# Reordering the head of an eight-core sequence-mixing and BitNet feed-forward kernel: bias rows, gamma and beta, and the first loads

### What is the reference?

```python
xn = layernorm(x, gamma, beta)                       # 1e-5, over 1024 features
proj = (xn @ W_in + b_in).reshape(B, T, 3, 1024)     # v, x1, x2
y = proj[:, :, 0].T
for i, kern in enumerate((k0, k1)):                  # 128 taps each, causal
    y = fft_conv(y, kern, T) * proj[:, :, i + 1].T
x = layernorm(x + x + (y.T @ W_out + b_out))         # the block adds x, the layer adds x again
h = bitlinear(x, norm1_w, w1)                        # rmsnorm, int8 activations, ternary weights
h = act_scale * square(relu(h)) + act_bias
x = layernorm(x + bitlinear(h, norm2_w, w2))
```

### Which lines change?

Bias inputs become bf16, and their matmuls too; they are issued one row at a time between the tiles, where the first all came before tile 0. `take_xnT` multiplies by gamma while it copies out of PSUM, and GpSimd adds beta in one operation on the whole tile. `normalise(0)` comes ahead of the first bias row on VectorE. The small loads move to ScalarE's queue and the bias loads to GpSimd's, ahead of W_in. SyncE issues x 0 to 2, then waits until the first third of W_in has landed (`win_in[0]`) before it issues x 3 to 8 and the filters. Transposes, projections, filters, and the adds of `bo` to x (`xadd`) take new places in the order.

```diff
@@ -92,6 +92,7 @@
...
     ones_sq = A("ones_sq", [128, 128], F32)
+    ones_row = A("ones_row", [1, 128], BF16)
     trig = A("trig", [128, 7 * 128], BF16)
@@ -129,7 +130,6 @@
...
     x1_b = A("x1b", [128, D], BF16)
-    o_y1 = ar.cur
     y1 = [A(f"y1_{i}", [128, D], BF16) for i in range(3)]
@@ -152,9 +152,8 @@
...
     kT = [A(f"kT{i}", [128, D], F32) for i in range(2)]
-    row_in = A("row_in", [1, OPROJ], F32)
-    ar.cur = o_y1
-    orow_in = A("orow_in", [1, D], F32)
+    row_in = A("row_in", [1, OPROJ], BF16)
+    orow_in = A("orow_in", [1, D], BF16)
 
@@ -287,11 +286,10 @@
...
 
-    ring = [("row", g) for g in range(4)] + [("t1", 0), ("t1", 1), ("t1", 2), ("v", 0), ("t1", 3),
-                                             ("v", 1), ("t1", 4), ("v", 2)]
-    ring += [("filt", 0), ("filt", 1), ("t1", 5), ("v", 3), ("t1", 6), ("v", 4), ("filt", 2),
-             ("filt", 3), ("t1", 7)]
-    ring += [("v", j) for j in range(5, LEAD)]
+    ring = [("row", 0), ("t1", 0), ("t1", 1), ("v", 0), ("t1", 2), ("v", 1), ("row", 1), ("t1", 3),
+            ("v", 2), ("row", 2), ("t1", 4), ("v", 3), ("row", 3), ("t1", 5), ("v", 4),
+            ("filt", 0), ("filt", 1), ("t1", 6), ("v", 5), ("t1", 7), ("v", 6), ("filt", 2),
+            ("filt", 3), ("v", 7)]
     for i in range(1, NALL):
@@ -367,16 +365,16 @@
...
 
-        def rows():
-            e.wait_ge(ones_set, 1)
-            e.wait_ge(row_ld, 32)
-            for g in range(4):
-                i = pair("row", g)
-                for h in range(2):
-                    src = row_in[:, g * D + h * 512:g * D + (h + 1) * 512] if g < 3 else \
-                        orow_in[:, h * 512:(h + 1) * 512]
-                    mm = e.matmul(half(i, h), ones_sq[0:1, :], src, start=True, stop=True)
-                mm.then_inc(row_mm, 1)
+        def row(g):
+            i = pair("row", g)
+            if g == 0:
+                e.wait_ge(ones_set, 2)
+                e.wait_ge(row_ld, 32)
+            for h in range(2):
+                src = row_in[:, g * D + h * 512:g * D + (h + 1) * 512] if g < 3 else \
+                    orow_in[:, h * 512:(h + 1) * 512]
+                mm = e.matmul(half(i, h), ones_row[:], src, start=True, stop=True)
+            mm.then_inc(row_mm, 1)
 
@@ -543,22 +541,28 @@
...
 
-        rows()
-        for j in range(3):
-            turn_xn(j)
-        for j in range(3):
-            proj_v(j)
-            if j < 2:
-                turn_xn(j + 3)
+        row(0)
+        turn_xn(0)
+        turn_xn(1)
+        proj_v(0)
+        turn_xn(2)
+        proj_v(1)
+        row(1)
+        turn_xn(3)
+        proj_v(2)
+        row(2)
+        turn_xn(4)
+        proj_v(3)
+        row(3)
+        turn_xn(5)
+        proj_v(4)
         filters(0)
-        turn_xn(5)
-        proj_v(3)
         turn_xn(6)
-        proj_v(4)
+        proj_v(5)
+        turn_xn(7)
+        proj_v(6)
         filters(1)
-        turn_xn(7)
-        for j in range(5, LEAD):
-            proj_v(j)
+        proj_v(7)
         for i in range(1, NALL):
@@ -625,12 +629,10 @@
...
 
-        def rows():
-            for g in range(3):
-                e.tensor_scalar(brow[g][:], ps[slot["row", g]][:], 1.0, None, OP.mult)._wait_ge(
-                    row_mm, g + 1).then_inc(row_set, 1)
-            e.tensor_scalar(bo[:], ps[slot["row", 3]][:], 0.5, None, OP.mult)._wait_ge(
-                row_mm, 4).then_inc(row_set, 1)
+        def row(g):
+            dst, scale = (brow[g], 1.0) if g < 3 else (bo, 0.5)
+            e.tensor_scalar(dst[:], ps[slot["row", g]][:], scale, None, OP.mult)._wait_ge(
+                row_mm, g + 1).then_inc(row_set, 1)
 
@@ -652,25 +654,29 @@
...
         def take_xnT(j):
-            e.tensor_scalar(xnT_b(j)[:], psT[slot["t1", j]][:, 0:D], 1.0, None, OP.mult)._wait_ge(
-                xn_turn, j + 1).then_inc(xnTh_set, 1)
+            if j == 0:
+                e.wait_ge(small_in, 80)
+            e.tensor_tensor(xnT_b(j)[:].rearrange("p (c r) -> p c r", c=8),
+                            psT[slot["t1", j]][:, 0:D].rearrange("p (c r) -> p c r", c=8),
+                            gamma_s[:].unsqueeze(2).to_broadcast([128, 8, 128]),
+                            OP.mult)._wait_ge(xn_turn, j + 1).then_inc(xnTh_set, 1)
 
...
             if j == 0:
-                e.wait_ge(row_set, 4)
+                e.wait_ge(row_set, 1)
             e.tensor_tensor(v_b(j)[:], ps[slot["v", j]][:], brow[0][:], OP.add)._wait_ge(
...
             if j < NHALO:
-                if j == 0:
-                    e.wait_ge(small_in, 80)
                 e.tensor_scalar(v_b(j)[:], v_b(j)[:], hm_s[:, j:j + 1], None, OP.mult)._wait_ge(
...
                 e.wait_ge(y1_set, j - 1)
+            if j == 1:
+                e.wait_ge(row_set, 4)
             e.tensor_tensor(x1_b[:], ps[slot["x1", j]][:], brow[1][:], OP.add)._wait_ge(
@@ -830,33 +836,37 @@
...
 
-        rows()
         normalise(0)
+        row(0)
         normalise(1)
         take_xnT(0)
-        normalise(2)
         tables()
         take_xnT(1)
+        normalise(2)
+        eval_v(0)
+        take_xnT(2)
         normalise(3)
-        take_xnT(2)
-        eval_v(0)
+        eval_v(1)
+        row(1)
+        take_xnT(3)
         normalise(4)
-        take_xnT(3)
-        eval_v(1)
+        eval_v(2)
+        row(2)
+        take_xnT(4)
         normalise(5)
-        take_xnT(4)
-        eval_v(2)
+        eval_v(3)
+        row(3)
+        take_xnT(5)
+        normalise(6)
+        eval_v(4)
         filters(0)
-        normalise(6)
-        take_xnT(5)
-        eval_v(3)
+        take_xnT(6)
         normalise(7)
-        take_xnT(6)
-        eval_v(4)
+        eval_v(5)
+        take_xnT(7)
+        eval_v(6)
         filters(1)
-        take_xnT(7)
-        for j in range(5, LEAD):
-            eval_v(j)
+        eval_v(7)
         for i in range(1, NALL):
@@ -1057,6 +1067,12 @@
...
 
+        e.dma_start(out=gamma_s[:], in_=gamma_t).then_inc(small_in, 16)
+        e.dma_start(out=beta_s[:], in_=beta_t).then_inc(small_in, 16)
+        e.dma_start(out=ident[:], in_=phase_d[:, 768:896]).then_inc(ident_in, 16)
+        e.dma_start(out=hm_s[:], in_=hm).then_inc(small_in, 16)
+        e.dma_start(out=asab[:, 0:1], in_=as_i[0, :].partition_broadcast(128)).then_inc(small_in, 16)
+        e.dma_start(out=asab[:, 1:2], in_=ab_i[0, :].partition_broadcast(128)).then_inc(small_in, 16)
         table(sin_set)
@@ -1154,13 +1170,15 @@
...
     def gpsimd_program(e):
+        e.dma_start(out=row_in[:], in_=b_in).then_inc(row_ld, 16)
+        e.dma_start(out=orow_in[:], in_=b_out).then_inc(row_ld, 16)
+        e.memset(ones_row[:], 1.0).then_inc(ones_set, 1)
+        e.memset(ones_sq[:], 1.0).then_inc(ones_set, 1)
         for g in range(3):
...
                     win_in[g], 16)
-            if g == 0:
-                e.memset(ones_sq[:], 1.0).then_inc(ones_set, 1)
 
@@ -1173,9 +1191,14 @@
...
 
-        def gamma_beta(j):
+        def beta_head(j):
             if j == 0:
                 e.wait_ge(small_in, 80)
+            s = xnT_b(j)[:].rearrange("p (c r) -> p c r", c=8)
+            e.tensor_tensor(s, s, beta_s[:].unsqueeze(2).to_broadcast([128, 8, 128]),
+                            OP.add)._wait_ge(*xnT_ready(j)).then_inc(xg_set, 1)
+
+        def gamma_beta(j):
             e.wait_ge(*xnT_ready(j))
@@ -1221,13 +1244,13 @@
...
         for j in range(LEAD):
-            gamma_beta(j)
-            if j >= 4:
-                xadd(j - 2)
+            beta_head(j)
         e.wait_ge(filt_mm, 4)
...
                         in_=W_out[c * 128:(c + 1) * 128, :]).then_inc(wo_in, 16)
+        for j in range(NHALO, 6):
+            xadd(j)
         for i in range(3, NALL):
@@ -1317,23 +1340,17 @@
...
         e.dma_start(out=phase[:], in_=phase_d[:, 0:768]).then_inc(phase_in, 16)
-        xload(0)
-        e.dma_start(out=row_in[:], in_=b_in).then_inc(row_ld, 16)
-        e.dma_start(out=orow_in[:], in_=b_out).then_inc(row_ld, 16)
-        e.dma_start(out=ident[:], in_=phase_d[:, 768:896]).then_inc(ident_in, 16)
-        xload(1)
-        e.dma_start(out=gamma_s[:], in_=gamma_t).then_inc(small_in, 16)
-        e.dma_start(out=beta_s[:], in_=beta_t).then_inc(small_in, 16)
-        e.dma_start(out=hm_s[:], in_=hm).then_inc(small_in, 16)
-        e.dma_start(out=asab[:, 0:1], in_=as_i[0, :].partition_broadcast(128)).then_inc(small_in, 16)
-        e.dma_start(out=asab[:, 1:2], in_=ab_i[0, :].partition_broadcast(128)).then_inc(small_in, 16)
-        xload(2)
+        for j in range(3):
+            xload(j)
+        e.wait_ge(win_in[0], 128)
         xload(3)
+        xload(4)
         kT_load(0)
-        xload(4)
+        xload(5)
+        xload(6)
         kT_load(1)
-        for j in range(5, 9):
-            xload(j)
+        xload(7)
+        xload(8)
         e.wait_ge(filt_mm, 4)
```

### What did one profiled run look like?

The page is one execution under the profiler, slowest core; times in us unless marked ns, Lnnn a source line. Parts: engine busy times, 40 slices in busy tenths (PEclk is TensorE's granted clock), DMA queues, the critical chain, the costliest instruction groups (busy, mean ns, idle before and its releaser), DMA issues.

```text
span 963.7 us, 13377 instructions; the slowest of 8 cores (951.8 to 963.7 us)
## 1 busy us (share of the span) xinstructions
PE 886.3 (92%) x4596; PEld 422.1 (44%) x4596; DVE 676.5 (70%) x848; ACT 594.0 (62%) x939; POOL 323.3 (34%) x369
## 2 busy tenths in 40 slices
PE   5799999999999999765649999999999999999996
PEld 2344444444444444322224444444444444444453
DVE  1568887776667777937546878778787777877763
ACT  4523368766666665437554677666776667766663
POOL 5693004333356666469561111111112111121110
PEclk9989999999899999978778999999999999999999
DMA  9989467667645657553430000000000000000001
GB/s 167 247 163 252 143 191 213 225 218 233 195 126 183 190 171 239 124 195 121 144 119 12 23 33 34 22 24 23 33 34 17 28 22 34 34 14 32 22 23 44
DMA packets 34197, 105.19 MB, mean 109 GB/s; under 512 B 4562, under 2 KB 4690, under 8 KB 34003
## 3 DMA queue, kind: packets, MB, share of 16 engines
q1 hardware_dynamic: 29236, 94.64, 31.2%
q0 software_dynamic: 4896, 9.70, 6.3%
HBM read 101.44 MB, written 12.58 MB: 118 GB/s over the span
## 4 chain that ended last, share of the span: by engine, by line
PE 52%; ACT 17%; issue 10%; POOL 7%; DMA 6%; DVE 6%; SPq 2%; ACTq 0%; POOLq 0%; DVEq 0%
PE ps L395 13%; PE ps L540 13%; PE ps L519 11%; PE ps L483 4%; PE ps L494 4%; ACT sqj L1037 4%; ACT xq2T L978 3%; DMA xr<-x_own 3%; DMA stg<-w_t 3%; PE ps L402 2%; PE ps L461 2%; PE ps L462 2%; ACT wq L992 2%; POOL stg L1220 2%; ACT r1s L1026 2%
## 5 line engine op out<-in xcount | busy, mean ns | idle before, releaser
L519 PE MATMUL ps<-wq,xq1T 128*128 128x512 fp8e4 x1024 | 232.3, 383 | 6.6 <-ACT xq1T L972 6.6
L1207 POOL TENSOR_SCALAR t2f<-r1s,asab 128x1024 f32<-128x1024 f32 x64 | 79.0, 1234 | 368.2 <-ACT r1s L1032 368.2
L519 PEld LDWEIGHTS ps<-wq,xq1T 128*128 128x128 bf16 x1024 | 100.3, 99 | 125.8 <-issue 11.4
L395 PE MATMUL ps<-Wg,xnT 128*128 128x512 bf16 x624 | 143.7, 385 | 2.4 <-ACT xnT L957 2.4
L789 DVE TENSOR_TENSOR t2f<-t2f,nw2r 128x1024 f32<-128x1024 f32 x64 | 80.9, 1264 | 88.8 <-ACT sqj L1037 88.8
L1026 ACT ACTIVATE r1s<-ps,ch 128x1024 f32<-128x1024 f32 x64 | 71.3, 1113 | 88.4 <-PE ps L519 88.4
L540 PE MATMUL ps<-wq2a,xq2T 128*128 128x512 fp8e4 x512 | 115.7, 379 | 0.6 <-ACT xq2T L978 0.6
L540 PE MATMUL ps<-wq2b,xq2T 128*128 128x512 fp8e4 x512 | 115.4, 384 | 0.0
L395 PEld LDWEIGHTS ps<-Wg,xnT 128*128 128x128 bf16 x624 | 61.2, 99 | 75.9 <-issue 13.2
L986 ACT ACTIVATE stg<-stg 128x1024 f32<-128x1024 f32 x64 | 66.8, 1045 | 29.5 <-DMA stg<-w_t 29.2
L791 DVE TENSOR_REDUCE am<-t2f 128x1 f32<-128x1024 f32 x64 | 78.1, 1220 | 2.2
(11 more groups left out here) (127 smaller groups left out, 1326.1 us busy)
## 6 DMA issues: line engine op xcount, KB each, us to landing
stg<-w_t SPq DMA_DIRECT2D x128, 512.0 KB, 6.4
out<-outb SPq DMA_DIRECT2D x16, 512.0 KB, 2.6
xr<-x_own SPq DMA_DIRECT2D x15, 512.0 KB, 5.3
Wg<-W_in POOLq DMA_DIRECT2D x24, 256.0 KB, 29.5
sc_xp<-xpo SPq DMA_DIRECT2D x16, 256.0 KB, 7.5
xp<-sc_xp SPq DMA_DIRECT2D x16, 256.0 KB, 2.6
Wo<-W_out POOLq DMA_DIRECT2D x8, 256.0 KB, 19.0
xrh<-x_halo SPq DMA_DIRECT2D x2, 512.0 KB, 9.0
```

The lines of the kernel that those rows point to most:

```text
L395: mm = e.matmul(half(i, h), xnT_b(j)[:, c * 128:(c + 1) * 128], Wg[g][:, c * D + h * 512:c * D + (h + 1) * 512], start=(c == 0), stop=(c = ...
L519: mm = e.matmul(half(i, h), xq1T[t % 2][:, dc * 128:(dc + 1) * 128], wq1[:, o:o + 512], start=(dc == 0), stop=(dc == 7))
L1207: e.tensor_scalar(t2f[c][:], r1s[c % 2][:], asab[:, 0:1], asab[:, 1:2], OP.mult, OP.add)._wait_ge(relu2_set, u + 1).then_inc(h_set, 1)
```

### How fast was the old version?

| what | value |
|---|---|
| time before, median of 3 | 962.24 us (961.51 to 962.62) |
| profiled execution, its own time | 965.28 us |
| span of its slowest core (3) | 963.7 us |
| spans of the 8 cores | 951.8 to 963.7 us |
| TensorE matmuls busy | 886.3 us, 92% |
| VectorE, ScalarE, GpSimd busy | 676.5, 594.0, 323.3 us |
| TensorE busy, 0 to 10, 10 to 20, 20 to 30, 30 to 40 us | 0.24, 10.00, 5.61, 7.80 us |
| TensorE busy, 40 to 50, 50 to 60, 60 to 70 us | 9.40, 9.23, 10.00 us |
| granted TensorE clock, 40 to 50, 50 to 60, 60 to 70, 70 to 80 us | 0.99, 0.81, 0.91, 1.00 |
| DMA share, 0 to 10 us, then each 10 us to 60, then 60 to 70 us | 0.77, 1.09, 1.05, 1.05, 1.05, 1.07, 0.45 |

### What happened to the run time?

Change in run time: -0.23%.

The changed kernel takes 960.42 us in the median where the kernel before, in the same rounds, takes 962.18 us. The ratio is 0.9977 with a 95% interval from 0.9969 to 0.9986, so the change gains some 2.2 us and not the 9 us that were forecast. The median holds a few disturbed executions, which the ratio leaves out.

A forecast was written before the change was run, and what follows sets the result against it. TensorE was taken to set the end: tile 0 about 11 us sooner, some 2 us given back, so the loop 8 to 10 us earlier, less perhaps 1 us in the weight stage; 962.2 - 9 = 953 us, range 946 to 960.

The forecast's parts named there:

- Where the path was: TensorE sets the end; behind the head it is dense, so nearly all of the loop's 8 to 10 us reaches the end.
- The landing of W_in: Head: tile 0's third of W_in lands at 20 to 22 us, not about 24, with x 3 to 8 held back.
- The bias rows: Bias matmuls on TensorE lie ahead of 26 us, where it would wait anyway; shortening them alone is worth little.
- What was given back: Head behind the first projection: tiles go at 4 to 4.8 us and lose some 2 us in all.
- Gamma and beta: Head: gamma in VectorE's copy takes about 1.2 us for 0.68; beta in one GpSimd pass some 2.1 for 3.7.
- The strongest way to the other side: Head: x 3 to 8 share engines with W_in's other pieces, tile 7's x some 15 us later, 965 us; slower: chance 0.06.

### Why was the prediction wrong?

The main cause: the loop behind the head starts only 2.6 us earlier (73.7 to 71.1 us, medians of the cores), and the end follows it with 2.2 us. The prediction had tile 0 start 11 us sooner, since its third of W_in would land at 20 to 22 us, and took off 2 us that the tiles behind it give back. The first projection did come 7.4 us earlier, at 24.5 us, but not 11 us, since that third lands no sooner than before (at 24.3 us, before at 23.1 us); and 4.8 us of the 7.4 were given back between the first projection and the loop.

**Where the path was, right.** TensorE's work behind the head sets the end. Over eight kernels that differ in the head alone, the loop's start and the end moved together: the loop 6.2 us later than before gave a ratio of 1.0073 (7.0 us), 2.6 us earlier gave 0.9977 (2.2 us), and 8.1 us earlier gave 0.9921 (7.6 us). The prediction's "nearly all of it reaches the end" holds.

**The landing of W_in, wrong.** The prediction put it at 20 to 22 us, because x 3 to 8 would no longer compete. They had hardly competed before. In the kernel before, SyncE's small loads stood ahead of x 2 to 8 in its queue (x of tile 2 was issued at 7.5 us, and at 2.5 us once they were moved), and from 8 to 20 us W_in moved 1.53 MB at 85% of the engines' time; after, it moved 1.59 MB at 86% (the slowest cores). Its slowest piece took 17.7 us from issue to landing before and 17.6 us after (medians of the cores). The bias loads that the change puts ahead of W_in on GpSimd put off its first issue from 1.6 to 3.0 us, which the prediction's sum did not have. Moving the small loads to another queue took that accidental order away, and the new wait puts the same order back on purpose: with the wait removed, W_in moved 0.78 MB in that stretch, the first projection started at 36.6 us, and the ratio was 1.0073. So the wait is needed, but it buys what was there already. No run puts the small loads alone back on SyncE; that they kept the order is read from these traces. With half of that third left out, and x 3 to 8 so let go sooner, the first projection started at 19.3 us and the ratio was 0.9921 (7.6 us of the 9 forecast): an earlier landing is worth what the prediction said, but the wait did not bring one.

**The bias rows, wrong.** The prediction called the shortening of their matmuls worth little, as TensorE would wait anyway. But the rows stood ahead of the first transpose on TensorE and of the first normalisation on VectorE, and tile 0 has a copy and beta still to go. With the rows put back into the changed kernel, in fp32 and up front, the first projection started at 30.5 us where W_in had landed at 24.7 us; the loop started at 73.3 us, and the ratio was 0.9997. Of the 7.4 us at the first projection 6 hang on the rows. In the kernel before, on the profiled core, the fourth row ended on VectorE at 25.0 us, and gamma and beta of tile 0 on GpSimd at 31.26 us:
```profile
23.79 1.23 DVE L632 TENSOR_SCALAR bo<-ps 128x1024 bf16<-128x1024 f32 x1 [2.19 <-PE ps L378]
...
27.81 3.45 POOL L1182 TENSOR_SCALAR xnTh<-xnTh,gamma_s,beta_s 128x128 bf16<-128x128 bf16 x8 [13.24 <-DVE xnTh L655]
...
32.20 1.01 PE L402 MATMUL ps<-ident,xn 128*128 128x128 bf16 x8 [4.46 <-DVE xn L651]
```
So the transpose of tile 2 (32.20 us), on which the prediction laid the wait, was only the last of two late things; without it the first projection could have started some 1.7 us sooner.

**What was given back, mis-sized.** The prediction had tiles go at 4 to 4.8 us behind the first projection and lose some 2 us in all; the loss was 4.8 us. TensorE's timeline on core 0 before the change, from the first projection on (start us, us, idle before):
```profile
31.99 4.73 PE L395 MATMUL ps<-Wg,xnTh 128*128 128x512 bf16 x16
...
40.90 0.61 PE L402 MATMUL ps<-ident,xn 128*128 128x128 bf16 x8 [0.28 <-DVE xn L651]
...
53.88 0.69 PE L402 MATMUL ps<-ident,xn 128*128 128x128 bf16 x8 [0.84 <-DVE xn L651]
54.40 4.37 PE L395 MATMUL ps<-Wg,xnTh 128*128 128x512 bf16 x16
58.60 4.38 PE L387 MATMUL ps<-kT,sine 128*128 128x512 f32 x8
```
The same after the change:
```profile
24.51 5.75 PE L393 MATMUL ps<-Wg,xnTh 128*128 128x512 bf16 x16 [7.26 <-DMA Wg<-W_in]
...
34.09 0.60 PE L376 MATMUL ps<-row_in,ones_row 1*128 1x512 bf16 x2
37.26 0.61 PE L400 MATMUL ps<-ident,xn 128*128 128x128 bf16 x8 [2.57 <-DVE xn L653]
...
43.76 3.61 PE L393 MATMUL ps<-Wg,xnTh 128*128 128x512 bf16 x16 [1.25 <-POOL xnTh L1198]
...
48.29 3.62 PE L393 MATMUL ps<-Wg,xnTh 128*128 128x512 bf16 x16
...
60.46 3.61 PE L393 MATMUL ps<-Wg,xnT 128*128 128x512 bf16 x16 [0.77 <-POOL xnT L1198]
```
Before, this stretch held 1.1 us of waits; after, it holds 4.6 us. The longest is the 2.57 us for tile 3 (2.4 to 3.0 us on the cores), whose x is issued only once W_in has landed: the price of the wait on SyncE, which the prediction did not put into its sum. Three bias rows of 0.6 us now stand among the tiles, 1.8 us in all. The first projection takes 1 us more behind its idle stretch (5.6 us to the next transpose, 4.6 us before): ten of its matmuls come 0.43 us apart, which for 512 columns is the lower level of 1.2 GHz though the granted clock reads 1.00 there, where five did before, and the others 0.22 us. Against these, the kernel before lost some 2.4 us on that core from 48 to 63 us to a granted clock of 0.83 (two projections and a filter took 4.2 us each where 3.45 us are usual), which the changed kernel did not show there (1.00 from 50 to 70 us). The sum is 3.5 + 1.8 + 1.0 - 2.4 = 3.9 us, of 4.4 us on that core. Core 4, whose granted clock was 1.00 from 20 to 80 us in both kernels, needs no such term: its waits grew by 1.6 us (3.1 to 4.7 us), and with the rows and the slower first projection that makes 4.4 of the 4.8 us given back there.

The late x of tile 3 can't simply be had back. With x of tile 3 issued ahead of SyncE's wait, TensorE's wait for that tile went away, W_in landed 1.9 us later, and the ratio was 0.9963 (0.9948 to 0.9978), not told apart from the change. The engines are full, so what comes sooner puts something else off.

**Gamma and beta, right.** The prediction had gamma in VectorE's copy cost 1.2 us for 0.68, and beta in one pass on GpSimd 2.1 us for 3.7. With the plain copy and the 8 pieces for each tile put back in the changed kernel, TensorE waited 4.2 us for GpSimd on the slowest core where it waited 1.4 to 2.1 us with the new form, the loop started at 74.4 us (some of that by a lower granted clock), and the ratio was 1.0002 (0.9984 to 1.0020). The longer copy on VectorE (1.22 us for 0.68) is paid for by beta in 2.2 us for 3.7.

**The strongest way to the other side, not seen.** There x 3 to 8, let go late, share the engines with the rest of W_in, x of tile 7 comes some 15 us later, and the kernel takes 965 us. That x came about 4 us later (54.57 against 50.74 us on the profiled cores), and nothing waited long for it: TensorE's last wait in the head is 0.77 us, for GpSimd.

What stays open: how much of the 4.8 us each item takes on every core, since the granted clock in the head differs between cores and executions; and whether two small gains are real, as their intervals overlap that of the change: 0.9965 with the second and last third of W_in issued only when the first has landed, and 0.9963 with x of tile 3 ahead of the wait.

### What carries over to other kernels?

Before crediting a held-back load with a faster rival, look at what the rival had before: bytes and share of each DMA queue in the stretch, not the list of what was issued. When small loads leave a queue, ask what they kept waiting, because the large loads behind them start sooner and take the engines from whatever the first tile needs. Work on an idle engine still costs if the first tile's chain stands behind it in program order: add up the whole chain to the first projection, not only the wait that came last.

### What did the runs show of the hardware that was not expected?

W_in, read as fp32 and stored as bf16, keeps all 16 DMA engines busy (108.9%) at 182 GB/s of what it stores, while a mix with plain fp32 loads moved 268 GB/s at about the same share (without the wait, 20 to 26 us). Two queues took turns by packets and not by time: 839 to 813 packets in the kernel before from 8 to 20 us, 84.9% and 22.6% of the time, and 293 to 295 without the wait from 20 to 26 us, 50.8% and 55.2%. Five loads of 4 KB or less took 12 to 17 us to land in the kernel before; x of tile 2, issued behind them on SyncE, took 19.4 us, where with the small loads on ScalarE's queue and no wait it took 10.4 us (medians of the cores).
